# Layer norm sums of a pre-norm attention and FFN layer: chunk sums on VectorE in f32, and one product over the partitions of their two bf16 parts

## The chip, the cores and the metric

One Trainium2 chip, all 8 cores. Each core computes 1024 of the 8192 tokens with a full copy of the weights; no core talks to another. The metric is the device time of the slowest core in microseconds (us). The profile below is one execution, read on its slowest core, core 4.

## The reference

One transformer layer, f32 in and out, x of 8192 tokens by 2048 features:

```python
x = x + attn(layernorm(x))      # q, k, v, o projections 2048 x 2048; softmax over the 16 heads of one token
x = x + ffn(layernorm(x))       # silu(x Wg) * (x Wu), 2 of 4 kept, then Wd; hidden size 8192

def _layernorm(x, axis=-1, eps=1e-5):
    m = jnp.mean(x, axis=axis, keepdims=True)
    v = jnp.var(x, axis=axis, keepdims=True)
    return (x - m) / jnp.sqrt(v + eps)
```

## The kernel before

Activations lie with the features on the 128 partitions: 2048 features are 16 chunks (NCH), and the tokens are columns. So a layer norm needs the sums of x and of x squared over 16 chunks and over 128 partitions. A core's 1024 tokens are two halves of 512 (`hf`), and each half is 4 blocks of 128 tokens (`b` 0 to 3 and 4 to 7).

The dense work is a list BLOCKS of one output chunk each: 16 products of 128x128 weights with 512 columns into one of four PSUM banks `pd` (n % 4), L354 to L386. Kinds are v, q, k, o, g (gate), u (up), d (down). The order is: v, q, k of half 0; q, k, v of half 1 with o of half 0 put in before the last 8 v blocks; the FFN of half 0 with o of half 1 put in before its last 8 d blocks; the FFN of half 1. All engines walk this list in program order, each with its own hand-placed extra steps, and they meet by semaphores alone. An engine that waits holds up all that stands behind it.

**Layer norm 1** (functions `ln1_*`). Blocks 0 to 3 are done at the start, blocks 4 to 7 during the q blocks of half 0 (LN1_AT: after q block 1, 4, 9 and 12 on ScalarE and VectorE; the sums on TensorE one dense block later; the rest two later). Per token block: VectorE casts x to bf16 (`xbb`, L522), ScalarE squares it (`sqb`, L416), TensorE multiplies a matrix of 1/2048 with the 16 chunks of each (L307, L310: 32 products of 128 columns), which sums over chunks in PSUM and over partitions in the array. Then ScalarE squares the mean (L422), VectorE forms the variance (L531), ScalarE takes logarithm and exponential (L424, L428), and VectorE centres (L532) and scales (L536) into `act`. x of blocks 4 to 7 comes into two buffers `xsb`; blocks 6 and 7 are loaded once blocks 4 and 5 have been applied.

**Layer norm 2** (functions `ln2_*`). After each o block, VectorE adds bias and residual (L661), ScalarE writes a bf16 copy `xb2` (L487) and a bf16 square `sq2` (L489), and TensorE, two dense blocks later, multiplies the ones matrix with each (L317, L318: 2 products of 512 columns per chunk, 32 per half). After the last, `ln2_rstd` (ScalarE) and `ln2_apply` (VectorE, 32 instructions L547 and L553) make the normalised half. In half 1, d blocks of half 0 follow the o blocks; their bank is emptied by VectorE (L679), which stands behind `ln2_apply` in its queue.

Of the kernel before, what the change touches and what calls it, by code (L numbers as in the profile page):

```python
# [19 lines left out]
NCH = 16  # L20
# [58 lines left out]
def build_program():  # L79
# [20 lines left out]
    def place(name, cols, dt, at=None):  # L100
        size = cols * (4 if dt == F32 else 2)
        off = top[0] if at is None else at
        if at is None:
            top[0] += -(-size // 32) * 32
        return nc.alloc_sbuf_tensor_at(name, [128, cols], dt, offset=off)
# [13 lines left out]
    m2a = [place("m2a%d" % k, 128, F32, at=at_b + 16384 + 512 * k) for k in range(2)]  # L119
    vra = [place("vra%d" % k, 128, F32, at=at_b + 18432 + 512 * k) for k in range(2)]  # L120
    rsa = [place("rsa%d" % k, 128, BF16, at=at_b + 20480 + 256 * k) for k in range(2)]
    kd = [place("kd%d" % k, 2048, BF16) for k in range(2)]
    ws = [place("ws%d" % k, 2048, BF16) for k in range(NSLOT)]
    v4 = [place("v4%d" % k, 1024, BF16) for k in range(2)]
# [1 line left out]
    at_t = top[0]  # L126
    top[0] += 16384
    xsb = [place("xsb%d" % k, 2048, F32, at=at_t + 8192 * k) for k in range(2)]
    xb2 = [place("xb2%d" % k, 512, BF16, at=at_t + 1024 * k) for k in range(2)]
    sq2 = [place("sq2%d" % k, 512, BF16, at=at_t + 2048 + 1024 * k) for k in range(2)]  # L130
    m2b = place("m2b", 512, F32, at=at_t + 4096)
    vrb = place("vrb", 512, F32, at=at_t + 6144)
    rsb = place("rsb", 512, BF16, at=at_t + 8192)
    tcb = [place("tcb%d" % k, 512, BF16, at=at_t + 9216 + 1024 * k) for k in range(2)]
    gs = [place("gs%d" % k, 512, F32, at=at_t + 2048 * k) for k in range(2)]
    mabs = place("mabs", 2048, BF16, at=at_t + 4096)
    mhl = place("mhl", 2048, BF16, at=at_t + 8192)
# [25 lines left out]
    def sem(name):  # L163
        return stk.enter_context(nc.semaphore(name))
# [14 lines left out]
    a_lg, a_mx, a_sub, a_exp = sem("att_logits"), sem("att_max"), sem("att_shifted"), sem("att_exp")  # L179
    a_dv, a_bd, a_pv, a_sq = sem("att_weights_step"), sem("att_weights"), sem("att_values"), sem("att_square")  # L180
    a_ms, a_log, a_rs, a_ap = sem("att_meansq"), sem("att_log"), sem("att_rstd"), sem("att_applied")
    l2_x1, l2_xb, l2_sq, l2_mm = sem("ln2_x1"), sem("ln2_cast"), sem("ln2_square"), sem("ln2_sums")
    l2_m2, l2_var, l2_log, l2_rs = sem("ln2_mean2"), sem("ln2_var"), sem("ln2_log"), sem("ln2_rstd")
    l2_cen, l2_ap = sem("ln2_centred"), sem("ln2_applied")
    silu, hid, mk, msk, yad = sem("silu"), sem("hidden"), sem("mask_step"), sem("masked"), sem("y_added")
# [21 lines left out]
    def x1_chunk(hf, c):  # L207
        return x1[hf][:, :].rearrange("p (b c t) -> p c b t", b=4, c=NCH)[:, c]

    def ln1_banks(b):  # L210
        if b % 2 == 0:
            return lg[:, 0:128], lg[:, 512:640]
        return po[:, 0:128], pm[:, 0:128]
# [7 lines left out]
    with nc.Block("main") as blk:  # L221
# [75 lines left out]
        def _(e):  # L297
            def ln1_sums(b):
                mean, ex2 = ln1_banks(b)
                if b == 0:  # L300
                    e.wait_ge(c_in, 32)
                e.wait_ge(l1_cast, b + 1)
                e.wait_ge(l1_sq, b + 1)
                if b >= 2:
                    e.wait_ge(l1_ap, b - 1)
                for c in range(NCH):
                    e.matmul(mean, ones[:, 0:128], xbb[b % 2][:, 128 * c:128 * (c + 1)],  # L307
                             start=(c == 0), stop=(c == NCH - 1))
                for c in range(NCH):
                    ins = e.matmul(ex2, ones[:, 0:128], sqb[b % 2][:, 128 * c:128 * (c + 1)],  # L310
                                   start=(c == 0), stop=(c == NCH - 1))
                ins.then_inc(l1_mm, 1)

            def ln2_sums(hf, c):
                e.wait_ge(l2_xb, 16 * hf + c + 1)
                e.wait_ge(l2_sq, 16 * hf + c + 1)
                e.matmul(lg[:, 0:512], ones[:, 0:128], xb2[c % 2][:, :], start=(c == 0), stop=(c == NCH - 1))  # L317
                e.matmul(lg[:, 512:1024], ones[:, 0:128], sq2[c % 2][:, :], start=(c == 0), stop=(c == NCH - 1)  # L318
                         ).then_inc(l2_mm, 1)

            def logits(u):
                q = qt[u // 8]
# [67 lines left out]
            for n in range(NB):  # L390
                dense(n)
                if n < 2:
                    ln1_sums(n + 2)
                for b in (4, 5, 6, 7):
                    if n == LN1_AT[b] + 1:
                        ln1_sums(b)
                if n >= 2 and BLOCKS[n - 2][0] == "o":
                    ln2_sums(BLOCKS[n - 2][1], BLOCKS[n - 2][2])
                for u in range(16):
                    for k in range(2):  # L400
                        if n == BASE[u] + 5 + 2 * k:
                            mean_square(u, k)
                    for k in range(2):
                        if n == BASE[u] + 4 + 2 * k:
                            values(u, k)
                    if n == BASE[u]:
                        logits(u)
# [3 lines left out]
        def _(e):  # L411
            def ln1_square(b):
                e.wait_ge(x_in[b], 16)
                if b >= 2:
                    e.wait_ge(l1_mm, b - 1)
                e.activation(sqb[b % 2][:, :], xs_of(b), AF.Square).then_inc(l1_sq, 1)  # L416

            def ln1_rstd(b):
# [9 lines left out]
                e.activation(rsa[b % 2][:, :], vra[b % 2][:, :], AF.Exp, scale=-0.5).then_inc(l1_rs, 1)  # L428

            def ln2_rstd(hf):  # L430
                e.wait_ge(l2_mm, 16 * (hf + 1))
                e.activation(m2b[:, :], lg[:, 0:512], AF.Square).then_inc(l2_m2, 1)
                e.wait_ge(l2_var, hf + 1)
                e.activation(vrb[:, :], vrb[:, :], AF.Ln, bias=eps_col).then_inc(l2_log, 1)
                e.wait_ge(l2_log, hf + 1)
                e.activation(rsb[:, :], vrb[:, :], AF.Exp, scale=-0.5).then_inc(l2_rs, 1)
# [28 lines left out]
            for n, (kind, hf, i) in enumerate(BLOCKS):  # L465
# [17 lines left out]
                if kind == "o":  # L483
                    e.wait_ge(l2_x1, 16 * hf + i + 1)
                    if i >= 2:
                        e.wait_ge(l2_mm, 16 * hf + i - 1)
                    e.activation(xb2[i % 2][:, :].rearrange("p (b t) -> p b t", b=4), x1_chunk(hf, i), AF.Copy  # L487
                                 ).then_inc(l2_xb, 1)
                    e.activation(sq2[i % 2][:, :].rearrange("p (b t) -> p b t", b=4), x1_chunk(hf, i), AF.Square  # L489
                                 ).then_inc(l2_sq, 1)  # L490
                if kind == "g":
# [25 lines left out]
        def _(e):  # L517
            def ln1_cast(b):
# [2 lines left out]
                    e.wait_ge(l1_ap, b - 1)  # L521
                e.tensor_copy(xbb[b % 2][:, :], xs_of(b)).then_inc(l1_cast, 1)  # L522

            def ln1_apply(b):
                mean, ex2 = ln1_banks(b)
                xs = xs_of(b).rearrange("p (c t) -> p c t", c=NCH)
                tc = xbb[b % 2][:, :].rearrange("p (c t) -> p c t", c=NCH)
                e.wait_ge(l1_m2, b + 1)
                if b >= 2:
                    e.wait_ge(l1_rs, b - 1)  # L530
                e.tensor_tensor(vra[b % 2][:, :], ex2, m2a[b % 2][:, :], ALU.subtract).then_inc(l1_var, 1)  # L531
                e.tensor_tensor(tc, xs, mean.unsqueeze(1).to_broadcast([128, NCH, 128]), ALU.subtract  # L532
                                ).then_inc(l1_cen, 1)
                e.wait_ge(l1_cen, b + 1)
                e.wait_ge(l1_rs, b + 1)
                e.tensor_tensor(act_block(b), tc, rsa[b % 2][:, :].unsqueeze(1).to_broadcast([128, NCH, 128]),  # L536
                                ALU.mult).then_inc(l1_ap, 1)

            def ln2_apply(hf):
                e.wait_ge(l2_m2, hf + 1)  # L540
# [114 lines left out]
            for n, (kind, hf, i) in enumerate(BLOCKS):  # L655
                bank = pd[n % 4]
                if kind == "o":
                    e.wait_ge(blk_mm, n + 1)
                    if hf == 1 and i == 0:
                        e.wait_ge(xr_in, 64)  # L660
                    e.scalar_tensor_tensor(x1_chunk(hf, i), bank[:, :].rearrange("p (b t) -> p b t", b=4),  # L661
                                           cst[:, C_BO + i:C_BO + i + 1], x1_chunk(hf, i), ALU.add, ALU.add
                                           ).then_inc(l2_x1, 1)
                if kind == "u":
                    gi = 64 * hf + i
                    q, s = i // 16, i % 16
                    e.wait_ge(blk_mm, n + 1)
                    e.wait_ge(silu, gi + 1)
                    e.tensor_tensor(hid_chunk(q, s), gs[gi % 2][:, :], bank[:, :], ALU.mult  # L669
                                    ).then_inc(hid, 1)  # L670
                    if i % 4 == 3:
                        keep_two(hf, i)
# [10 lines left out]
                    ln2_apply(BLOCKS[n - 2][1])  # L683
                for b in (4, 5, 6, 7):
                    if n == LN1_AT[b]:
                        ln1_cast(b)
                    if n == LN1_AT[b] + 2:
                        ln1_apply(b)
                for u in range(16):
# [82 lines left out]
```

## Time and profile before

| | |
|---|---|
| median of 3 runs | 1941.87 us (1939.83 to 1941.96) |
| the profiled execution | 1940.39 us, span on core 4 1938.9 us |
| spans of the eight cores | 1935.6 to 1938.9 us |
| TensorE matmul busy | 1834.0 us, 95% of the span |
| VectorE, ScalarE, GpSimd busy | 664.4, 436.2, 74.8 us |
| chain that ended last | 86% TensorE, 5% VectorE, 4% issue, 3% ScalarE |
| mean granted TensorE clock, core 4 | 0.987 of full |

How to read it: the span is the time from the first to the last instruction of a core; the chain is followed back from the last instruction through what released each step. TensorE's busy share is read with care, since its products overlap; the start of one instruction to the start of the next tells more. The granted clock is the share of 2.4 GHz that the chip lets TensorE run at; 0.50 is 1.2 GHz.

### The profile page before, as it was taken

The page shows a single profiled execution, that of the slowest core. Times are in us where ns is not written, and L with a number is a line of the kernel's source. Part 1 is how long each engine was busy: PE and PEld are TensorE (multiplying, and loading weights), DVE is VectorE, ACT ScalarE, POOL GpSimd, SP SyncE. Part 2 cuts the span into 40 slices and gives each one's busy share as a digit, 9 for nine tenths or more (in the row PEclk, how much of TensorE's full clock was granted, in tenths as well). Part 3 has the DMA queues.
Part 4 walks back from the last instruction along what each step waited for, and adds up shares of the span by engine and source line. Part 5 has one row for each costly group of instructions (what it writes and reads, how often), then busy time and mean ns, then how long its engine had stood idle before and what let it go on. Part 6 is the DMA issues. An engine that isn't in the chain of part 4 may idle for free.

```text
span 1938.9 us, 25283 instructions; the slowest of 8 cores (1935.6 to 1938.9 us)
## 1 busy us (share of the span) xinstructions
PE 1834.0 (95%) x9514; PEld 844.8 (44%) x9696; DVE 664.4 (34%) x1000; ACT 436.2 (22%) x485; POOL 74.8 (4%) x124
## 2 busy tenths in 40 slices
PE   6999988999888889989999999899999999999999
PEld 3444443444333344434444444344444444444444
DVE  4020254323454545352323311433344224313411
ACT  3366676432223322231000002200000000000000
POOL 1100111001000000000000000000000000000000
PEclk9999999999989999999999999999999999999999
DMA  8764654355544445464545555455544455454445
GB/s 250 210 174 142 185 169 141 121 172 163 175 136 136 152 126 158 147 217 144 151 153 154 152 176 168 142 154 153 154 153 152 153 153 155 151 154 152 153 152 152
DMA packets 91221, 308.06 MB, mean 159 GB/s; under 512 B 10464, under 2 KB 18912, under 8 KB 89568
## 3 DMA queue, kind: packets, MB, share of 16 engines
q1 hardware_dynamic: 83328, 279.16, 47.1%
q0 software_dynamic: 7776, 27.27, 4.7%
q8 instruction: 81, 1.33, 0.3%
q14 instruction: 36, 0.29, 0.1%
HBM read 285.42 MB, written 12.58 MB: 154 GB/s over the span
## 4 chain that ended last, share of the span: by engine, by line
PE 86%; DVE 5%; issue 4%; ACT 3%; DMA 1%; SPq 0%; DVEq 0%; ACTq 0%; POOL 0%; POOLq 0%
PE pd L384 79%; PE pd L374 5%; DMA ws<-wv 1%; DVE act L593 1%; ACT pm L450 1%; PE po L344 1%; ACT rso L454 1%; DVE tcb L547 1%; ACT sqb L416 0%; PE lg L318 0%; DMA kd<-kA 0%; PE lg L317 0%; ACT L450 0%; PE lg L333 0%; ACT qA L481 0%
## 5 line engine op out<-in xcount | busy, mean ns | idle before, releaser
L384 PE MATMUL pd<-act,ws 128*128 128x512 bf16 x5507 | 1233.5, 382 | 8.8 <-issue 1.6
L384 PEld LDWEIGHTS pd<-act,ws 128*128 128x128 bf16 x5632 | 551.0, 98 | 668.0 <-issue 17.2
L384 PE MATMUL pd<-hid,ws 128*128 128x512 bf16 x2005 | 444.0, 381 | 11.3 <-DVE x1A L679 9.0
L384 PEld LDWEIGHTS pd<-hid,ws 128*128 128x128 bf16 x2048 | 200.3, 98 | 252.0 <-issue 12.3
L669 DVE TENSOR_TENSOR hid<-gs,pd 128x512 bf16<-128x512 f32 x128 | 87.9, 687 | 524.9 <-PE pd L384 524.5
L496 ACT ACTIVATE gs<-pd 128x512 f32<-128x512 f32 x128 | 76.4, 597 | 809.4 <-PE pd L384 796.5
L374 PE MATMUL pd<-ws,act 128*128 128x512 bf16 x499 | 112.1, 379 | 4.2 <-DVE act L536 2.2
L679 DVE TENSOR_TENSOR x1B<-x1B,pd 128x512 f32<-128x512 f32 x64 | 43.5, 687 | 151.6 <-PE pd L384 151.6
L679 DVE TENSOR_TENSOR x1A<-x1A,pd 128x512 f32<-128x512 f32 x64 | 43.1, 686 | 129.7 <-PE pd L384 128.9
L374 PEld LDWEIGHTS pd<-ws,act 128*128 128x128 bf16 x512 | 49.5, 98 | 63.2 <-issue 4.6
L344 PE MATMUL po<-bd,v 128*128 128x128 bf16 x128 | 13.5, 234 | 56.7 <-DVE act L593 42.8
L593 DVE TENSOR_TENSOR act<-po,rso 128x512 bf16<-128x512 f32 x32 | 32.3, 1009 | 90.9 <-ACT rso L454 90.9
L558 DVE TENSOR_REDUCE amx<-lg 128x32 f32<-128x1024 f32 x16 | 19.6, 1224 | 87.4 <-PE lg L333 87.4
L496 ACT ACT_TABLE_LOAD x23 | 29.5, 1283 | 57.6 <-PE pd L384 52.5
L481 ACT ACTIVATE kB<-pd 128x512 bf16<-128x512 f32 x16 | 37.4, 2338 | 21.4 <-PE pd L384 21.4
L481 ACT ACTIVATE qA<-pd 128x512 bf16<-128x512 f32 x16 | 37.6, 2349 | 19.8 <-PE pd L384 19.8
L481 ACT ACTIVATE qB<-pd 128x512 bf16<-128x512 f32 x16 | 37.4, 2338 | 19.8 <-PE pd L384 19.8
L481 ACT ACTIVATE kA<-pd 128x512 bf16<-128x512 f32 x16 | 37.3, 2333 | 17.6 <-PE pd L384 17.6
L487 ACT ACTIVATE xb<-x1B 128x512 bf16<-128x512 f32 x16 | 10.1, 630 | 130.2 <-DVE x1B L661 130.2
L344 PEld LDWEIGHTS po<-bd,v 128*128 128x128 bf16 x128 | 8.9, 102 | 68.0 <-issue 66.2
L475 ACT ACTIVATE vtk<-pd 128x512 bf16<-128x512 f32 x32 | 19.1, 596 | 75.7 <-PE pd L374 75.7
L446 ACT ACTIVATE sqo<-po 128x512 bf16<-128x512 f32 x32 | 23.1, 721 | 42.2 <-PE po L344 42.2
(95 smaller groups left out, 785.1 us busy)
## 6 DMA issues: line engine op xcount, KB each, us to landing
ws<-wg SPq DMA_DIRECT2D x128, 512.0 KB, 3.9
ws<-wu SPq DMA_DIRECT2D x128, 512.0 KB, 3.9
ws<-wd SPq DMA_DIRECT2D x128, 512.0 KB, 3.9
ws<-wv SPq DMA_DIRECT2D x32, 512.0 KB, 4.6
ws<-wq SPq DMA_DIRECT2D x32, 512.0 KB, 4.4
ws<-wk SPq DMA_DIRECT2D x32, 512.0 KB, 4.0
ws<-wo SPq DMA_DIRECT2D x32, 512.0 KB, 4.5
x1A<-x SPq DMA_DIRECT2D x4, 1024.0 KB, 14.3
```

What stands on the lines that cost most here:

```text
L344: ins = e.matmul(po[:, 128 * (g % 4):128 * (g % 4 + 1)], v4[u % 2][:, 128 * g:128 * (g + 1)], bd[u % 2][:, 128 * g:128 * (g + 1)], start=T ...
L374: ins = e.matmul(bank[:, :], act[hf][:, tok:tok + 128], w_slot(w)[:, 512 * (c % 4):512 * (c % 4 + 1)], start=(c == 0), stop=(c == NCH - 1))
L384: ins = e.matmul(bank[:, :], w_slot(w)[:, 128 * c:128 * (c + 1)], rhs, start=(c == 0), stop=(c == NCH - 1))
L446: e.activation(sqo[:, :], po[:, :], AF.Square).then_inc(a_sq, 1)
L450: e.activation(pm[:, :], pm[:, :], AF.Ln, bias=eps_col).then_inc(a_log, 1)
L454: e.activation(rso[:, :], pm[:, :], AF.Exp, scale=-0.5, bias=rms_col).then_inc(a_rs, 1)
L481: e.activation(dst[:, :].rearrange("p (t h) -> p h t", h=H)[:, i], pd[n % 4][:, :], AF.Copy).then_inc(qk_ev, 1)
L496: e.activation(gs[gi % 2][:, :], pd[n % 4][:, :], AF.Silu).then_inc(silu, 1)
L558: e.tensor_reduce(amx[:, :], l3, AX.X, ALU.max).then_inc(a_mx, 1)
L593: e.tensor_tensor(act[u // 8][:, :].rearrange("p (h t) -> p h t", h=H)[:, :, t0:t0 + 32], po[:, :].rearrange("p (t h) -> p h t", h=H), rso ...
L669: e.tensor_tensor(hid_chunk(q, s), gs[gi % 2][:, :], bank[:, :], ALU.mult).then_inc(hid, 1)
L679: e.tensor_tensor(x1_chunk(hf, co), x1_chunk(hf, co), bank[:, :].rearrange("p (b t) -> p b t", b=4), ALU.add).then_inc(yad, 1)
```

## The change

The sums over the 16 chunks move from TensorE to VectorE, and stay in f32. What is left is one sum over the partitions, for which the f32 value is split in a bf16 part and a bf16 rest, multiplied one after the other into the same bank.

Layer norm 1 is changed for blocks 4 to 7 alone: the cast of x and the 32 products go; VectorE reduces x and the squares over the chunks, with a view whose innermost step is one chunk (128 elements: 512 bytes in x, 256 in the squares), then makes the two parts, and TensorE does 2 products of 256 columns. Layer norm 2 is changed in both halves: the bf16 copy on ScalarE goes, and of TensorE's products 32 per half go and 4 come; VectorE adds x and the f32 square of every chunk to a running sum (`acc2`) behind L661, and splits it after the last chunk.

```diff
@@ tensor: ln1_sums, ln2_sums
+                if b >= 4:
+                    e.wait_ge(l1_red, 4 * (b - 3))
+                    e.wait_ge(l1_ap, b - 1)
+                    both = (lg, pm)[b % 2][:, 0:256]
+                    e.matmul(both, ones[:, 0:128], hla[0][:, :], start=True, stop=False)
+                    e.matmul(both, ones[:, 0:128], hla[1][:, :], start=False, stop=True).then_inc(l1_mm, 1)
+                    return
...
-            def ln2_sums(hf, c):
-                e.wait_ge(l2_xb, 16 * hf + c + 1)
-                e.wait_ge(l2_sq, 16 * hf + c + 1)
-                e.matmul(lg[:, 0:512], ones[:, 0:128], xb2[c % 2][:, :], start=(c == 0), stop=(c == NCH - 1))
-                e.matmul(lg[:, 512:1024], ones[:, 0:128], sq2[c % 2][:, :], start=(c == 0), stop=(c == NCH - 1)
-                         ).then_inc(l2_mm, 1)
+            def ln2_sums(hf):
+                e.wait_ge(l2_add, 34 * (hf + 1))
+                for k in range(2):
+                    bank = lg[:, 512 * k:512 * (k + 1)]
+                    e.matmul(bank, ones[:, 0:128], hl2[0][:, 512 * k:512 * (k + 1)], start=True, stop=False)
+                    ins = e.matmul(bank, ones[:, 0:128], hl2[1][:, 512 * k:512 * (k + 1)], start=False, stop=True)
+                ins.then_inc(l2_mm, 1)
...
-                if n >= 2 and BLOCKS[n - 2][0] == "o":
-                    ln2_sums(BLOCKS[n - 2][1], BLOCKS[n - 2][2])
+                if n >= 2 and BLOCKS[n - 2][0] == "o" and BLOCKS[n - 2][2] == NCH - 1:
+                    ln2_sums(BLOCKS[n - 2][1])
@@ scalar: the o blocks
-                        e.wait_ge(l2_mm, 16 * hf + i - 1)
-                    e.activation(xb2[i % 2][:, :].rearrange("p (b t) -> p b t", b=4), x1_chunk(hf, i), AF.Copy
-                                 ).then_inc(l2_xb, 1)
+                        e.wait_ge(l2_add, 34 * hf + 2 * (i - 1))
@@ vector: new functions
+            def ln1_reduce(b):
+                if b >= 5:
+                    e.wait_ge(l1_mm, b)
+                e.wait_ge(x_in[b], 16)
+                e.tensor_reduce(sma[:, 0:128], xs_of(b).rearrange("p (c t) -> p t c", c=NCH), AX.X, ALU.add
+                                ).then_inc(l1_red, 1)
+                e.wait_ge(l1_sq, b + 1)
+                e.tensor_reduce(sma[:, 128:256], sqb[b % 2][:, :].rearrange("p (c t) -> p t c", c=NCH), AX.X, ALU.add
+                                ).then_inc(l1_red, 1)
+                e.wait_ge(l1_red, 4 * (b - 4) + 2)
+                e.tensor_copy(hla[0][:, :], sma[:, :]).then_inc(l1_red, 1)
+                e.wait_ge(l1_red, 4 * (b - 4) + 3)
+                e.tensor_tensor(hla[1][:, :], sma[:, :], hla[0][:, :], ALU.subtract).then_inc(l1_red, 1)
...
+            def ln2_add(hf, c):
+                acc = acc2[:, 0:512].rearrange("p (b t) -> p b t", b=4)
+                e.wait_ge(l2_x1, 16 * hf + c + 1)
...
+                    e.tensor_tensor(acc, acc, x1_chunk(hf, c), ALU.add).then_inc(l2_add, 1)
...
+            def ln2_split(hf):
+                e.wait_ge(l2_add, 34 * hf + 32)
+                e.tensor_copy(hl2[0][:, :], acc2[:, :]).then_inc(l2_add, 1)
+                e.wait_ge(l2_add, 34 * hf + 33)
+                e.tensor_tensor(hl2[1][:, :], acc2[:, :], hl2[0][:, :], ALU.subtract).then_inc(l2_add, 1)
@@ vector: the walk over the blocks
+                    if i >= 1:
+                        ln2_add_square(hf, i - 1)
+                    ln2_add(hf, i)
+                    if i == NCH - 1:
+                        ln2_add_square(hf, i)
+                        ln2_split(hf)
...
                     if n == LN1_AT[b]:
-                        ln1_cast(b)
+                        ln1_reduce(b)
```

On TensorE, at q blocks 1 to 6 of half 0 before (`pd` is the bank of a dense block; `lg`, `po`, `pm` are banks that hold the sums of token blocks 4 and 5):

```order
L384 MATMUL pd<-act_43,ws_67 128x512 x16
L307 MATMUL lg<-xbb_53,ones_s 128x128 x16
L310 MATMUL lg<-sqb_55,ones_s 128x128 x16
L384 MATMUL pd<-act_43,ws_68 128x512 x16
L384 MATMUL pd<-act_43,ws_69 128x512 x16
L384 MATMUL pd<-act_43,ws_70 128x512 x16
L307 MATMUL po<-xbb_54,ones_s 128x128 x16
L310 MATMUL pm<-sqb_56,ones_s 128x128 x16
```

and now, at the same place:

```order
L399 MATMUL pd<-act_43,ws_70 128x512 x16
L313 MATMUL lg<-hla_64,ones_s 128x256
L314 MATMUL lg<-hla_65,ones_s 128x256
L399 MATMUL pd<-act_43,ws_71 128x512 x16
L399 MATMUL pd<-act_43,ws_72 128x512 x16
L399 MATMUL pd<-act_43,ws_73 128x512 x16
L313 MATMUL pm<-hla_64,ones_s 128x256
L314 MATMUL pm<-hla_65,ones_s 128x256
```

The sums stand between the same two dense blocks as before; only their number and their source changed. On VectorE, the rows from the end of token block 4 to token block 5 before:

```order
L531 TENSOR_TENSOR vra_59<-lg,m2a_57 128x128 [waits ln1_mean2,ln1_rstd]
L532 TENSOR_TENSOR xbb_53<-xsb_79,lg 128x2048
L536 TENSOR_TENSOR act_44<-xbb_53,rsa_61 128x16x128 [waits ln1_centred,ln1_rstd]
L522 CAST xbb_54<-xsb_80 128x2048 [waits x_in5,ln1_applied]
L531 TENSOR_TENSOR vra_60<-pm,m2a_58 128x128 [waits ln1_mean2,ln1_rstd]
```

and now:

```order
L563 TENSOR_TENSOR vra_59<-lg,m2a_57 128x128 [waits ln1_mean2,ln1_rstd]
L564 TENSOR_TENSOR xbb_53<-xsb_82,lg 128x2048
L568 TENSOR_TENSOR act_44<-xbb_53,rsa_61 128x16x128 [waits ln1_centred,ln1_rstd]
L546 TENSOR_REDUCE sma<-xsb_83 128x128 [waits ln1_sums,x_in5]
L549 TENSOR_REDUCE sma<-sqb_56 128x128 [waits ln1_square]
L552 CAST hla_64<-sma 128x256 [waits ln1_reduced]
L554 TENSOR_TENSOR hla_65<-sma,hla_64 128x256 [waits ln1_reduced]
L563 TENSOR_TENSOR vra_60<-pm,m2a_58 128x128 [waits ln1_mean2,ln1_rstd]
```

Where one cast stood behind block 4's last step, four instructions stand now, and TensorE's products of block 5 wait for the last of them.

## Rows read from the trace of the kernel before

**Rows 1.** Timeline: start us, us busy, engine, line, what; evictions of k blocks.

```profile
159.14 2.34 ACT L481 ACTIVATE kA<-pd 128x512 bf16<-128x512 f32 x1 [1.12 <-PE pd L384]
...
197.13 2.33 ACT L481 ACTIVATE kA<-pd 128x512 bf16<-128x512 f32 x1 [1.12 <-PE pd L384]
```

**Rows 2.** Timeline of TensorE over one o block with its sums.

```profile
391.88 3.62 PE L384 MATMUL pd<-act,ws 128*128 128x512 bf16 x16
...
395.33 0.38 PE L317 MATMUL lg<-xb,ones_s 128*128 128x512 bf16 x1
...
395.76 3.62 PE L384 MATMUL pd<-act,ws 128*128 128x512 bf16 x16
```

**Rows 3.** Timeline at layer norm 1, token blocks 4 to 7.

```profile
91.26 2.35 ACT L481 ACTIVATE qA<-pd 128x512 bf16<-128x512 f32 x1 [1.12 <-PE pd L384]
93.12 2.19 ACT L416 ACTIVATE sqb<-xsb 128x2048 bf16<-128x2048 f32 x1
...
95.55 1.05 PE L307 MATMUL lg<-xbb,ones_s 128*128 128x128 bf16 x16 [0.94 <-ACT sqb L416]
...
97.55 10.31 PE L384 MATMUL pd<-act,ws 128*128 128x512 bf16 x47
101.05 2.33 ACT L481 ACTIVATE qA<-pd 128x512 bf16<-128x512 f32 x1 [3.50 <-PE pd L384]
...
106.75 1.23 DVE L536 TENSOR_TENSOR act<-xbb,rsa 128x2048 bf16<-128x2048 bf16 x1 [0.17 <-DVE xbb L532]
...
109.56 1.05 PE L307 MATMUL po<-xbb,ones_s 128*128 128x128 bf16 x16 [1.70 <-ACT sqb L416]
...
111.56 17.21 PE L384 MATMUL pd<-act,ws 128*128 128x512 bf16 x78
...
129.71 1.05 PE L307 MATMUL lg<-xbb,ones_s 128*128 128x128 bf16 x16 [0.93 <-ACT sqb L416]
...
143.28 1.05 PE L307 MATMUL po<-xbb,ones_s 128*128 128x128 bf16 x16 [1.27 <-ACT sqb L416]
```

**Rows 4.** Groups by line and shape: busy us, mean ns of one; idle before.

```profile
L669 DVE TENSOR_TENSOR hid<-gs,pd 128x512 bf16<-128x512 f32 x128 | 87.9, 687 | 524.9 <-PE pd L384 524.5 <-issue 0.2
...
L481 ACT ACTIVATE qA<-pd 128x512 bf16<-128x512 f32 x16 | 37.6, 2349 | 19.8 <-PE pd L384 19.8
...
L593 DVE TENSOR_TENSOR act<-po,rso 128x512 bf16<-128x512 f32 x32 | 32.3, 1009 | 90.9 <-ACT rso L454 90.9
...
L558 DVE TENSOR_REDUCE amx<-lg 128x32 f32<-128x1024 f32 x16 | 19.6, 1224 | 87.4 <-PE lg L333 87.4
...
L661 DVE SCALAR_TENSOR_TENSOR x1B<-pd,cst_s,x1B 128x512 f32<-128x512 f32 x16 | 12.0, 751 | 48.8 <-PE pd L384 48.8
...
L522 DVE CAST xbb<-xsb 128x2048 bf16<-128x2048 f32 x4 | 4.9, 1221 | 0.2 <-DVE cm L653 0.2
L532 DVE TENSOR_TENSOR xbb<-x1A,po 128x2048 bf16<-128x2048 f32 x2 | 4.6, 2278 | 0.0
```

**Rows 5.** Timeline of TensorE around the first and last of six long waits.

```profile
514.41 0.58 PE L344 MATMUL po<-bd,v 128*128 128x128 bf16 x4 [4.62 <-DVE bd L587]
514.80 6.09 PE L384 MATMUL pd<-act,ws 128*128 128x512 bf16 x16
520.72 0.38 PE L352 MATMUL pm<-sqo,ones_s 128*128 128x512 bf16 x1
...
868.57 0.58 PE L344 MATMUL po<-bd,v 128*128 128x128 bf16 x4 [7.18 <-DVE act L593]
868.95 4.82 PE L384 MATMUL pd<-act,ws 128*128 128x512 bf16 x16
873.60 0.38 PE L352 MATMUL pm<-sqo,ones_s 128*128 128x512 bf16 x1
```

**Rows 6.** Stretch, us, TensorE busy, granted clock, DMA share, GB/s.

```profile
516.00:518.00 2.00, 2.00 (x6) 0.50 0.00 0
```

**Rows 7.** Timeline of TensorE at the d blocks behind layer norm 2.

```profile
1262.66 9.35 PE L384 MATMUL pd<-hid,ws 128*128 128x512 bf16 x31 [8.81 <-DVE x1A L679]
```

More of the change, by code:

```diff
@@ L121, in build_program @@
     rsa = [place("rsa%d" % k, 128, BF16, at=at_b + 20480 + 256 * k) for k in range(2)]
+    sma = place("sma", 256, F32, at=at_b + 21504)
+    hla = [place("hla%d" % k, 256, BF16, at=at_b + 22528 + 512 * k) for k in range(2)]
     kd = [place("kd%d" % k, 2048, BF16) for k in range(2)]
@@ L128, in build_program @@
     xsb = [place("xsb%d" % k, 2048, F32, at=at_t + 8192 * k) for k in range(2)]
[L129 to L134, printed above, removed]
+    sq2 = [place("sq2%d" % k, 512, F32, at=at_t + 2048 * k) for k in range(2)]
+    hl2 = [place("hl2%d" % k, 1024, BF16, at=at_t + 2048 * k) for k in range(2)]
+    acc2 = place("acc2", 1024, F32, at=at_t + 4096)
+    m2b = place("m2b", 512, F32, at=at_t + 8192)
+    vrb = place("vrb", 512, F32, at=at_t + 10240)
+    rsb = place("rsb", 512, BF16, at=at_t + 12288)
+    tcb = [place("tcb%d" % k, 512, BF16, at=at_t + 13312 + 1024 * k) for k in range(2)]
     gs = [place("gs%d" % k, 512, F32, at=at_t + 2048 * k) for k in range(2)]
@@ L181, in build_program @@
     a_ms, a_log, a_rs, a_ap = sem("att_meansq"), sem("att_log"), sem("att_rstd"), sem("att_applied")
-    l2_x1, l2_xb, l2_sq, l2_mm = sem("ln2_x1"), sem("ln2_cast"), sem("ln2_square"), sem("ln2_sums")
+    l2_x1, l2_sq, l2_add, l2_mm = sem("ln2_x1"), sem("ln2_square"), sem("ln2_added"), sem("ln2_sums")
+    l1_red = sem("ln1_reduced")
     l2_m2, l2_var, l2_log, l2_rs = sem("ln2_mean2"), sem("ln2_var"), sem("ln2_log"), sem("ln2_rstd")
@@ L210, in ln1_banks @@
     def ln1_banks(b):
+        if b >= 4:
+            bank = (lg, pm)[b % 2]
+            return bank[:, 0:128], bank[:, 128:256]
         if b % 2 == 0:
@@ L301, in ln1_sums @@
                     e.wait_ge(c_in, 32)
+                if b >= 4:
+                    e.wait_ge(l1_red, 4 * (b - 3))
[4 more added lines that the diff above has]
+                    return
                 e.wait_ge(l1_cast, b + 1)
@@ L415, in ln1_square @@
                     e.wait_ge(l1_mm, b - 1)
+                if b >= 6:
+                    e.wait_ge(l1_red, 4 * (b - 5))
                 e.activation(sqb[b % 2][:, :], xs_of(b), AF.Square).then_inc(l1_sq, 1)
@@ L430, in ln2_rstd @@
             def ln2_rstd(hf):
-                e.wait_ge(l2_mm, 16 * (hf + 1))
+                e.wait_ge(l2_mm, hf + 1)
                 e.activation(m2b[:, :], lg[:, 0:512], AF.Square).then_inc(l2_m2, 1)
@@ L485, in _ @@
                     if i >= 2:
-                        e.wait_ge(l2_mm, 16 * hf + i - 1)
-                    e.activation(xb2[i % 2][:, :].rearrange("p (b t) -> p b t", b=4), x1_chunk(hf, i), AF.Copy
-                                 ).then_inc(l2_xb, 1)
+                        e.wait_ge(l2_add, 34 * hf + 2 * (i - 1))
+                    if i < 2 and hf == 1:
+                        e.wait_ge(l2_mm, 1)
                     e.activation(sq2[i % 2][:, :].rearrange("p (b t) -> p b t", b=4), x1_chunk(hf, i), AF.Square
@@ L537, in ln1_apply, with ln2_add_square @@
                                 ALU.mult).then_inc(l1_ap, 1)
+            def ln2_add(hf, c):
+                acc = acc2[:, 0:512].rearrange("p (b t) -> p b t", b=4)
+                e.wait_ge(l2_x1, 16 * hf + c + 1)
+                if c == 0:
+                    e.tensor_copy(acc, x1_chunk(hf, c)).then_inc(l2_add, 1)
+                else:
+                    e.wait_ge(l2_add, 34 * hf + 2 * c)
+                    e.tensor_tensor(acc, acc, x1_chunk(hf, c), ALU.add).then_inc(l2_add, 1)
+            def ln2_add_square(hf, c):
+                acc = acc2[:, 512:1024]
+                e.wait_ge(l2_sq, 16 * hf + c + 1)
+                if c == 0:
+                    e.tensor_copy(acc, sq2[c % 2][:, :]).then_inc(l2_add, 1)
+                else:
+                    e.wait_ge(l2_add, 34 * hf + 2 * c)
+                    e.tensor_tensor(acc, acc, sq2[c % 2][:, :], ALU.add).then_inc(l2_add, 1)
+            def ln2_split(hf):
[3 more added lines that the diff above has]
+                e.tensor_tensor(hl2[1][:, :], acc2[:, :], hl2[0][:, :], ALU.subtract).then_inc(l2_add, 1)
             def ln2_apply(hf):
@@ L660, in _ @@
                         e.wait_ge(xr_in, 64)
+                        e.wait_ge(l2_ap, 16)
                     e.scalar_tensor_tensor(x1_chunk(hf, i), bank[:, :].rearrange("p (b t) -> p b t", b=4),
```

## The prediction, made before the run

> **What bounds the kernel now.** I read the shares of busy time and the chain that ended last first: TensorE holds 86% of the chain, so a product taken away is worth its time on TensorE wherever TensorE does not then stand and wait. Next I read the timeline at both places of the change. A dense block takes 3.453 us: the evictions of k blocks start at 159.14 and 197.13, eleven blocks apart [rows 1]. An o block with its two sums takes 395.76 - 391.88 = 3.88 us [rows 2], so one 512-column product costs (3.88 - 3.453)/2 = 0.215 us.
>
> At layer norm 1 the picture is another one. TensorE waits for ScalarE's square every time: 0.94, 1.70, 0.93 and 1.27 us [rows 3]. There TensorE is not the bound; the latency of a chain is: evict a q block, square, sums. Whatever lengthens that chain costs its full length, four times, and the reader should keep this apart from layer norm 2, where the sums run two blocks late and wait for nothing.
>
> **Layer norm 2: what goes.** 64 products of 512 columns become 8: 56 x 0.2155 = 12.1 us saved. VectorE gets, per o block, two additions of 512 f32 beside the residual: 0.75 + 2 x 0.69 = 2.13 us [rows 4], with L669's 687 ns as the price of an addition, under the 3.45 us of a block, so that it keeps up. After the last o block it must do the residual (from 0.3 us behind the block's end), three additions, a cast of 1024 and a subtraction of 1024. From L522 (1221 ns for 2048, so 0.16 us + 0.52 ns per element: 0.69 us) and from L532 and L669 (2278 ns and 687 ns: 0.16 us + 1.04 ns per element: 1.22 us) [rows 4], this is 0.3 + 0.75 + 3 x 0.69 + 0.69 + 1.22 + 0.3 for hand-overs = 5.3 us. TensorE comes to the sums two blocks, 6.9 us, after that same end. So the split is hidden with 1.6 us to spare. If it were not, every microsecond of it would be paid in half 1, where the wait of 8.81 us behind `ln2_apply` [rows 7] starts from those sums; as it is, that wait stays as it was. ScalarE's copy of 0.6 us per block goes, hidden already: nothing.
>
> **Layer norm 1: what comes.** The sum for token block b runs on VectorE as: reduce x (D), reduce the squares (D), cast 256 (0.29), subtract 256 (0.42), with about 0.1 us before each dependent one and 0.24 us to TensorE. The casts and the subtraction are priced by the same two lines as above.
>
> Block 4: the reduction of x is done long before. The square ends at 93.12 + 2.19 = 95.31 [rows 3]; then 0.1 + D + 0.1 + 0.29 + 0.1 + 0.42 + 0.24, so that TensorE starts its products at 96.56 + D and, after 0.25 us for two of 256 columns and the hand-over, the dense work at 96.8 + D, where it was 97.55. Cost: D - 0.75. Block 6 has the same shape (its wait was 0.93 against 0.94).
>
> Block 5: VectorE does this only behind block 4's last step, which ends at 106.75 + 1.23 = 107.98, that is 6.93 us after the eviction at 101.05 [rows 3]. Both reductions lie behind it: 6.93 + 2D + 1.25 + 0.25 = 8.43 + 2D, and the dense work restarted 111.56 - 101.05 = 10.51 after that eviction. Cost: 2D - 2.08. Block 7 has the same shape. Together 2 x (3D - 2.83) = 6D - 5.66.
>
> **The size of D** is not shown: no reduction of the trace reads with a step. From below: L558 reduces 1024 adjacent f32 in 1224 ns, so 2048 take 1.224 + 1.07 = 2.29 us, and L532 has 2.28 for 2048 [rows 4]. From above: L481, which moves 512 elements with a step of 16 on its write, takes 2349 ns [rows 4], 4.6 ns per element, so 9.4 us. Between them stands L593, on VectorE itself: its two inputs are viewed from (t h) to (h t), a step of 16 f32, and it takes 1009 ns where L669 takes 687: 0.63 ns more per element [rows 4]. It is the nearest row (same engine, stepped reads), so D = 2.29 + 2048 x 0.63 = 3.58 us, and the sum is 6 x 3.58 - 5.66 = 15.8 us. Both reductions are given this price, though the squares are bf16.
>
> Here the Trainium skill speaks against the change: Vector Engine (DVE) Microarchitecture Reference, section 5.2 Measured stream behaviour on trn2, has a port run at full rate only while consecutive elements come in runs of at least two adjacent 4-byte words, and gives 1.73 ns per column for one source that hops at every element. The trace agrees as far as it goes: L593 is (1009 - 157)/512 = 1.66 ns per element. By the page D is an estimated 0.15 + 2048 x 1.73 ns = 3.7 us and the whole change 0.7 us dearer than by the row.
>
> **The clock.** TensorE now waits, before the products, 96.56 + 3.58 - 94.61 = 5.5 us for blocks 4 and 6 (the dense block ended at 95.55 - 0.94), and for blocks 5 and 7 from 109.56 - 1.70 = 107.86 to 101.05 + 8.18 + 2D = 116.4, 8.5 us. The trace has six waits of 4.6 to 7.2 us in the attention of half 1, the first and the last in [rows 5]. The dense block behind the first takes 520.72 - 514.80 = 5.92 us, behind the last 873.60 - 868.95 = 4.65, where 3.45 is normal; inside the first of these blocks the granted clock is 0.50, the 1.2 GHz level [rows 6]. The six lose 1.2 to 2.7 us each, 1.86 in the mean. Four such waits: 7.4 us (4.8 to 10.7).
>
> **The sum.** -12.1 + 15.8 + 7.4 = +11.1 us. Against the profiled execution's 1940.4 that is 1951.5; the median of the runs stands 1.5 us above that execution, so 1953.0. With D from 3.2 to 4.2 and the clock from 4.8 to 10.7 the likeliest case alone spans 1948 to 1960.
>
> **Rivals.**
> - Steps cost nothing (D = 2.29). For it: the reductions read 32-bit words at one element per turn anyway, as L558 does; against it: L593. Layer norm 1 costs 6 x 2.29 - 5.66 = 8.1; the waits are 4.2 and 5.9 us, of which the two long ones surely lower the clock (3.7) and the short ones perhaps (7.4 in all). Net -0.3 to +3.4: 1941.6 to 1945.3. No change. Chance 0.2.
> - Steps cost nothing, and the clock stays up, since q blocks around it are dense and no attention step breaks them: 8.1 - 12.1 = -4.0, 1937.9, faster. It decides if the four waits together add less than 8.2 us, restarts at half clock included. Against it: all six waits over 4.6 us in the trace show the lower level after them. Chance 0.1.
> - Steps cost much more, since 128 elements is a wider hop than L593's 16: at D = 5 it is 24.3 + 7.4 - 12.1 = +19.6, 1961.5, and at the bound D = 9.4 it is +46, 1988. Chance 0.12.
> - The split of layer norm 2 is late: VectorE's 5.3 us would have to grow past 6.9. At 2 us over, some 4 us more in both halves at most: 1957. Chance 0.03.
>
> Forecast as given: 0.55.
>
> **Chances.** 0.2% is 3.9 us, about what a measurement of this kernel can tell from no change. Faster than 1938: the second rival, 0.1. Within: the first, and a thin edge of the forecast, 0.21. Slower: the rest, 0.69. The range leaves out most of the second rival and the far part of the third: 1940.5 to 1962.
>
> **What would show it.** Right: the two reductions (L546, L549) at about 3.6 us; TensorE's longest waits before L313 at 5.5 and 8.5 us by turns; granted clock 0.50 behind them; o blocks of 3.45 us with no wait at L332; the wait behind `ln2_apply` still 8.8 us. Wrong: reductions near 2.3 or over 5 us, or f32 and bf16 reductions of different length; a clock of 1.00 through 95 to 160 us; a wait of TensorE at L332. I would be most wrong if D is far from L593's rate, for it counts six times.

## The result

The changed kernel takes 1954.04 us (median of 10 runs, 1953.25 at the least) against 1942.34 us for the kernel before in the same sessions: ratio 1.0063, 95% interval 1.0052 to 1.0074, so 12.2 us slower (10.1 to 14.4) by that ratio. The forecast was 1953.0. The profiled execution took 1954.76 us with a span of 1953.2 us on core 4, 14.3 us over the span of before on the same core.

### The profile page after: what moved, and what is told of

It reads as the page before. It is cut to its first block, busy times and chain, and to the rows that moved or that the text cites. A ratio compares the mean times of both kernels' runs of the same rounds, so it can differ in the third digit from the quotient of the medians.

```text
span 1953.2 us, 25058 instructions; the slowest of 8 cores (1949.6 to 1953.2 us)
## 1 busy us (share of the span) xinstructions
PE 1825.6 (93%) x9339; PEld 836.5 (43%) x9520; DVE 735.5 (38%) x1080; ACT 420.3 (22%) x453; POOL 74.6 (4%) x124
## 4 chain that ended last, share of the span: by engine, by line
PE 86%; DVE 6%; issue 4%; ACT 3%; DMA 1%; SPq 0%; DVEq 0%; ACTq 0%
PE pd L399 79%; PE pd L389 5%; DMA ws<-wv 1%; DVE act L651 1%; ACT pm L467 1%; DVE sma L549 1%; PE po L359 1%; ACT rso L471 1%; DVE tcb L605 1%; DVE xbb L564 0%; ACT L467 0%; PE lg L348 0%; DVE bd L645 0%; ACT sqb L433 0%; DVE mabs L672 0%
## 5 line engine op out<-in xcount | busy, mean ns | idle before, releaser
L399 PEld LDWEIGHTS pd<-hid,ws 128*128 128x128 bf16 x2048 | 200.7, 98 | 252.0 <-issue 12.9
L506 ACT ACTIVATE sq<-x1B 128x512 f32<-128x512 f32 x16 | 10.1, 629 | 132.4 <-DVE x1B L720 132.4
L549 DVE TENSOR_REDUCE sma<-sqb 128x128 f32<-128x2048 bf16 x4 | 14.4, 3601 | 56.2 <-ACT sqb L433 56.2
```

Source lines behind the costliest of these rows:

```text
L399: ins = e.matmul(bank[:, :], w_slot(w)[:, 128 * c:128 * (c + 1)], rhs, start=(c == 0), stop=(c == NCH - 1))
L549: e.tensor_reduce(sma[:, 128:256], sqb[b % 2][:, :].rearrange("p (c t) -> p t c", c=NCH), AX.X, ALU.add).then_inc(l1_red, 1)
```

## The profile after

The page of the changed kernel, its first lines:

```profile
span 1953.2 us, 25058 instructions; the slowest of 8 cores (1949.6 to 1953.2 us)
...
PE 1825.6 (93%) x9339; PEld 836.5 (43%) x9520; DVE 735.5 (38%) x1080; ACT 420.3 (22%) x453; POOL 74.6 (4%) x124
```

TensorE has 8 us less to do and the span is 14 us longer: the loss lies in waits, and in time at the lower clock behind them. The two reductions, by source line (ns least, median and most; first and last start us):

```profile
L546 DVE TENSOR_REDUCE sma<-xsb x4: 3666/3678/3726, 40.3 to 159.4; 128x128 f32<-128x2048 f32 x4
```

```profile
L549 DVE TENSOR_REDUCE sma<-sqb x4: 3560/3600/3643, 95.9 to 163.0; 128x128 f32<-128x2048 bf16 x4
```

D is 3.68 us for x and 3.60 for the squares; the forecast had 3.58 from L593 [rows 4]. The timeline of layer norm 1, the answer to [rows 3]:

```profile
91.74 2.35 ACT L498 ACTIVATE qA<-pd 128x512 bf16<-128x512 f32 x1 [1.12 <-PE pd L399]
93.60 2.19 ACT L433 ACTIVATE sqb<-xsb 128x2048 bf16<-128x2048 f32 x1
...
95.89 3.64 DVE L549 TENSOR_REDUCE sma<-sqb 128x128 f32<-128x2048 bf16 x1 [51.86 <-ACT sqb L433]
99.63 0.29 DVE L552 CAST hla<-sma 128x256 bf16<-128x256 f32 x1
100.03 0.43 DVE L554 TENSOR_TENSOR hla<-sma,hla 128x256 bf16<-128x256 f32 x1
...
100.72 0.37 PE L313 MATMUL lg<-hla,ones_s 128*128 128x256 bf16 x1 [5.62 <-DVE hla L554]
...
101.10 12.12 PE L399 MATMUL pd<-act,ws 128*128 128x512 bf16 x47
...
106.41 2.34 ACT L498 ACTIVATE qA<-pd 128x512 bf16<-128x512 f32 x1 [8.36 <-PE pd L399]
...
111.68 1.22 DVE L568 TENSOR_TENSOR act<-xbb,rsa 128x2048 bf16<-128x2048 bf16 x1 [0.17 <-DVE xbb L564]
...
112.82 3.67 DVE L546 TENSOR_REDUCE sma<-xsb 128x128 f32<-128x2048 f32 x1
...
116.40 3.57 DVE L549 TENSOR_REDUCE sma<-sqb 128x128 f32<-128x2048 bf16 x1
...
121.15 0.37 PE L313 MATMUL pm<-hla,ones_s 128*128 128x256 bf16 x1 [7.94 <-DVE hla L554]
...
126.86 2.33 ACT L498 ACTIVATE qA<-pd 128x512 bf16<-128x512 f32 x1 [10.36 <-PE pd L399]
```

The reader is to see the chain in the order in which it was priced: square, reduction, cast, subtraction, product; and for the next token block both reductions behind L568. The waits are 5.62 and 7.94 us, and again 5.61 and 7.94 for the other two. From the restart at 101.10 to the eviction of that block at 106.41 pass 5.31 us, where [rows 3] have 101.05 - 97.55 = 3.50. TensorE's stretches of 2 us show the clock behind it (us, busy and count, granted clock, DMA share, GB/s):

```profile
94.00:96.00 2.00, 1.10 (x6) 1.00 0.92 297
...
98.00:100.00 2.00, 0.00 (x0) 0.50 0.70 283
100.00:102.00 2.00, 1.28 (x5) 0.50 0.03 8
102.00:104.00 2.00, 2.00 (x6) 0.50 0.00 0
104.00:106.00 2.00, 2.00 (x10) 0.92 0.00 0
106.00:108.00 2.00, 2.00 (x11) 1.00 0.31 98
```

It falls from 1.00 to 0.50 during the wait, with TensorE idle, and is back early in the stretch from 104 to 106 us, some 3 us after the restart. The four restarts lose 1.8, 1.8, 2.9 and 2.4 us, by the time from the products of the sums to the next eviction. Layer norm 2, in the half where it decides, around its sums:

```profile
1242.76 0.75 DVE L720 SCALAR_TENSOR_TENSOR x1B<-pd,cst_s,x1B 128x512 f32<-128x512 f32 x1 [1.31 <-PE pd L399]
...
1246.21 0.75 DVE L720 SCALAR_TENSOR_TENSOR x1B<-pd,cst_s,x1B 128x512 f32<-128x512 f32 x1 [1.31 <-PE pd L399]
...
1249.06 0.69 DVE L593 CAST hl<-acc 128x1024 bf16<-128x1024 f32 x1
1249.86 1.23 DVE L595 TENSOR_TENSOR hl<-acc,hl 128x1024 bf16<-128x1024 f32 x1
...
1252.85 0.38 PE L332 MATMUL lg<-hl,ones_s 128*128 128x512 bf16 x1
```

The o blocks come 1246.21 - 1242.76 = 3.45 us apart. The split ends at 1251.09, TensorE comes to it at 1252.85 and waits for nothing: 1.8 us to spare, where 1.6 was forecast. TensorE's waits in total (us, times, longest) hold the rest:

```profile
PE pm L313 <- DVE hla L554: 15.9, 2, 7.9
PE po L359 <- DVE bd L645: 14.6, 3, 5.0
...
PE lg L313 <- DVE hla L554: 11.2, 2, 5.6
PE pd L399 <- DVE x1A L744: 9.1, 2, 8.9
```

The wait behind `ln2_apply` is 8.9 us as it was 8.81 [rows 7]. The wait for `bd`, in the attention of half 1, has its longest at 5.0 us, where [rows 5] show 4.62; that was not forecast and comes back below.

**The ledger by stages**, from the starts of evictions and residuals in each trace, us. "Layer norm 1" is from the first q eviction of half 0 to the first o block of half 0; "layer norm 2" from the first o block to the first gate block in half 0, plus from the first o block to `ln2_rstd`'s logarithm in half 1; "half 0 FFN" from the first gate block to the first o block of half 1, with the attention of half 1 in it. In the sessions of the experiments many cores, of the kernel before too, had a lower mean clock (in the traces 0.81 for some 150 us of dense work, which cost 15 to 25 us each time), unequally often from kernel to kernel, so the ratios given below carry this, and spans and stages are those of the cores without it.

| kernel | cores | layer norm 1 | layer norm 2 | half 0 FFN | span, median |
|---|---|---|---|---|---|
| before | 8 | 294.6 to 297.0 | 159.3 | 696.1 to 699.3 | 1937.1 |
| after | 8 | 317.1 to 319.7 | 147.2 | 699.9 to 701.6 | 1951.4 |
| layer norm 2 alone | 4 | 294.6 to 296.8 | 147.2 | 699.6 to 701.4 | 1927.6 |
| layer norm 1 alone | 6 | 317.2 to 319.5 | 159.3 | 696.7 to 697.6 | 1959.7 |
| adjacent reductions | 2 | 308.8, 309.0 | 147.2 | 701.4, 701.5 | 1941.8 |
| kept busy | 2 | 310.8, 311.1 | 147.2 | 700.3, 700.4 | 1941.4 |
| late, VectorE sums | 6 | 282.4 to 282.8 | 147.2 | 700.0 to 701.3 | 1915.0 |
| late, chunk sums | 6 | 289.3 to 291.1 | 147.2 | 699.5 to 701.9 | 1922.4 |
| places only | 2 | 289.3, 289.8 | 159.3 | 696.7, 699.1 | 1929.9 |

So the change costs some 24 us at layer norm 1, gains 12.2 at layer norm 2, and costs 2 to 3 in a stage that it does not touch (medians of the eight cores: 295.1 to 318.9, and 698.4 to 701.1).

## The experiments

### Each half of the change alone

Layer norm 2 alone: layer norm 1 as before the change.

```diff
-                if b >= 4:
-                    e.wait_ge(l1_red, 4 * (b - 3))
...
-                    return
...
-                        ln1_reduce(b)
+                        ln1_cast(b)
```

> Layer norm 2 changed, layer norm 1 as before the change. My theory: 56 products of 0.2155 us go and nothing comes in their place, so about 1942.3 - 12.1 = 1930 us; o blocks 3.45 us apart; the wait behind ln2_apply stays at 8.8 us. Rival: part of the loss sits in layer norm 2 (VectorE's additions delay the residual, or the split is late): then the gain is well under 12 us, 1935 or more.

> The kernel with layer norm 2 alone changed, once more, for its time against the kernel before in a less disturbed session. The first one showed undisturbed cores at 1924 to 1928 us where the kernel before has 1936 to 1939, so -11 or -12 us, ratio 0.994; the rival (part of the loss sits in layer norm 2) wants under -7.

Measured: ratio 0.9821 (0.9727 to 0.9916) in the first session and 0.9917 (0.9884 to 0.995) in the second. Its spans and clocks by core:

```profile
core 0: 1945.8 us, clock 0.974
...
core 2: 1927.0 us, clock 0.987
core 3: 1928.3 us, clock 0.986
...
core 6: 1924.1 us, clock 0.988
core 7: 1928.2 us, clock 0.986
```

The four cores at 0.986 to 0.988 stand 9.5 us under the cores of before (medians 1927.6 and 1937.1). The stage of layer norm 2 gives all of its 12.2 us, which speaks for the theory; what is missing from 12 is for the most part in the FFN stage, +2 here (700.6 against 698.4), and not in the parts that the rival named.

Layer norm 1 alone is the kernel before with `ln1_reduce` and the two products of 256 columns.

```diff
+                if b >= 4:
+                    e.wait_ge(l1_red, 4 * (b - 3))
...
+                    return
...
-                        ln1_cast(b)
+                        ln1_reduce(b)
```

> Layer norm 1 changed for token blocks 4 to 7, layer norm 2 as before the change. My theory: the whole loss is here, four longer waits (+15.5) and four restarts at the lower clock (+9.3), so about 1942.3 + 24.8 = 1967 us. Rival: the two parts are not independent (the later start of all that follows, other clock drops in the attention), and the two halves of the change do not add up to the +12 us of the whole within 2 us.

Measured on six cores: median span 1959.7, +22.6 against before where +24.8 was expected, with waits of 7.9 to 8.0 and 5.6 to 5.7 us at the same places. There is no ratio of this kernel. The two halves add up to -9.5 + 22.6 = +13.1 where the whole has +14.3 between the profiles. They add up within 2 us, so the rival falls, and the FFN stage is at its old length (697) without the changed layer norm 2.

### The step of the reductions

```diff
-                e.tensor_reduce(sma[:, 0:128], xs_of(b).rearrange("p (c t) -> p t c", c=NCH), AX.X, ALU.add
+                e.tensor_reduce(sma[:, 0:128], xs_of(b).rearrange("p (t c) -> p t c", c=NCH), AX.X, ALU.add
...
-                e.tensor_reduce(sma[:, 128:256], sqb[b % 2][:, :].rearrange("p (c t) -> p t c", c=NCH), AX.X, ALU.add
+                e.tensor_reduce(sma[:, 128:256], sqb[b % 2][:, :].rearrange("p (t c) -> p t c", c=NCH), AX.X, ALU.add
```

> The changed kernel, but both reductions of layer norm 1 view the same 2048 elements with the 16 summed ones adjacent (so they sum other elements than layer norm 1 needs). My theory: the step is what costs, the reductions take 2.3 us instead of 3.6 to 3.7, and the chain shortens by 2 x 1.3 for two token blocks and 1.3 for the other two: 1954.0 - 7.8 = 1946 us, and lower by up to 4 more if the two shorter waits (4.3 us) no longer lower the clock. Rival: a reduction of 128 groups of 16 costs 3.6 us in any layout (a cost per group), and the time stays at 1954.

This kernel sums other elements than layer norm 1 needs, and as many. The same line on core 0, with the 16 summed elements side by side:

```profile
L546 DVE TENSOR_REDUCE sma<-xsb x4: 2277/2279/2286, 38.7 to 151.2; 128x128 f32<-128x2048 f32 x4
```

```profile
L549 DVE TENSOR_REDUCE sma<-sqb x4: 2276/2281/2286, 94.3 to 153.3; 128x128 f32<-128x2048 bf16 x4
```

2.28 us against 3.68 and 3.60: the step costs 1.32 to 1.40 us per reduction and the number of groups nothing, so the rival falls. The stage of layer norm 1 is 10 us shorter. 8.1 of these are the chain (three reductions per pair of token blocks, twice); the waits are now 4.4 and 5.3 us:

```profile
PE pm L313 <- DVE hla L554: 10.5, 2, 5.3
...
PE lg L313 <- DVE hla L554: 8.6, 2, 4.4
```

The clock still fell with the shortest wait, 4.25 us for token block 6, so of the "up to 4 more" of the expectation only some 2 us came, the 10 less the 8.1:

```profile
139.05 0.27 PE L313 MATMUL lg<-hla,ones_s 128*128 128x256 bf16 x1 [4.25 <-DVE hla L554]
```

```profile
140.00:142.00 2.00, 2.00 (x6) 0.50 0.00 0
```

By the median of its two cores the span is 1941.8, 9.6 us under the changed kernel's. The ratio to the kernel before is 1.0107 (1.0028 to 1.0187).

### The clock

```diff
                 if b >= 4:
+                    for _ in range((23, 34)[b % 2]):
+                        e.matmul(po[:, :], ones[:, 0:128], act[0][:, 0:512], start=True, stop=True)
                     e.wait_ge(l1_red, 4 * (b - 3))
```

> The changed kernel, with products nobody reads (23 or 34 of 512 columns into an idle bank) issued ahead of TensorE's wait for the split sums, a little less than the wait lasts. My theory: the waits are as long, but the granted clock stays at 1.00 and the four restarts lose nothing: 1954.0 - 9.3 = 1945 us. Rival: the dense block behind a wait is slow for another reason (weights or the bank late), or the clock falls anyway: no gain.

> The changed kernel with unread products ahead of TensorE's waits, once more, for its time. My theory: the four restarts at half clock are worth 9.3 us, so -9.3 + 12.2 = +2.9 us against the kernel before, ratio 1.0015. Rival (the clock costs little or nothing): 1.006 as the changed kernel.

The timeline of core 0, from the unread products to the eviction of the block behind them:

```profile
93.78 5.13 PE L311 MATMUL po<-act,ones_s 128*128 128x512 bf16 x23
...
99.65 0.27 PE L315 MATMUL lg<-hla,ones_s 128*128 128x256 bf16 x1 [0.74 <-DVE hla L556]
...
99.88 10.52 PE L401 MATMUL pd<-act,ws 128*128 128x512 bf16 x48
103.59 2.34 ACT L500 ACTIVATE qA<-pd 128x512 bf16<-128x512 f32 x1 [6.67 <-PE pd L401]
```

and its granted clock:

```profile
102.00:104.00 2.00, 2.00 (x11) 1.00 0.00 0
```

The chain is as long as in the changed kernel, TensorE's idle time is 0.74 us instead of 5.62, the clock stays at 1.00, and from restart to eviction pass 3.71 us instead of 5.31. The stage is 7.8 us shorter (318.9 to 311.1, medians of the eight cores), under the 9.3 of the expectation, which was taken from core 4, one of the dearer ones. What is left of the loss, 311.1 against 295.1 before, is 16.0 us, the chain alone. Neither session gave a ratio, so the time rests on the stage and on two cores at 1941.1 and 1941.7 us, 4.3 us over before where 2.9 was expected.

### The same sums at later places

```diff
-LN1_AT = {4: AT["q", 0, 0] + 1, 5: AT["q", 0, 0] + 4, 6: AT["q", 0, 0] + 9, 7: AT["q", 0, 0] + 12}
+LN1_AT = {4: AT["q", 0, 0] + 1, 5: AT["q", 0, 0] + 8, 6: AT["q", 0, 0] + 15, 7: AT["q", 0, 0] + 22}
...
-                    if n == LN1_AT[b] + 1:
+                    if n == LN1_AT[b] + 4:
...
-                    if n == LN1_AT[b] + 2:
+                    if n == LN1_AT[b] + 5:
```

The last pair stands in ScalarE's and in VectorE's walk. Three kernels have these places: the changed one, the one with layer norm 2 alone changed, and the one before.

> The changed kernel with layer norm 1 of token blocks 4 to 7 spread out: seven dense blocks between token blocks, TensorE's products four dense blocks behind the square's place instead of one, the scaling one block later. My theory: every chain (8.1 us at most from eviction to split) is over before TensorE comes to the products, so the four waits (27.1 us) and the four restarts at half clock go; layer norm 1 then costs 4 x 0.25 us. Against the kernel before: -12.1 (layer norm 2) - 12.7 (what layer norm 1 costs there, waits and 128 products) + 1 = -23.8, so a ratio of 0.9877. Rival: the steps are slow because ScalarE's eviction of the q blocks is in the way, or another wait opens later (the scaling late for the q blocks of half 1): 5 us or more of the waits remain.

> The late kernel once more, for its time beside the kernel before. From the stages of the first run (first q eviction to first o block 282.8 us against 294.6 to 297; the two stages of layer norm 2 -12.2; the FFN of half 0 +2.8 as in every kernel with the changed layer norm 2): -21 to -23 us, ratio 0.988 to 0.989. Rival: the ratio of 0.985 of the first session is the kernel's own, and the stages miss some 6 us.

> Layer norm 2 changed, layer norm 1 with the sums on TensorE as before the change, and the same late places as in the run with the changed sums. My theory: -12.1, and the four waits of the kernel before (4.8 us) go, while its 128 products of 128 columns stay (about 7.8 us): -16.9, ratio 0.9913, some 7 us slower than the same places with VectorE's sums. Rival: the products of 128 columns hide behind something and cost nothing: then both late kernels are alike.

> The kernel before with nothing changed but the places of layer norm 1 for token blocks 4 to 7 (seven dense blocks apart, the products four behind). My theory: only its four waits of 4.8 us go, the 128 products stay: ratio 0.9975, and the first q eviction to the first o block takes 290 us as in the late kernel with chunk sums. Rival: the placing alone gives all that the late kernel gained over the kernel with layer norm 2 alone changed (12 us, ratio 0.994).

The late kernel with VectorE's sums, core 3 of the second session:

```profile
94.86 3.74 DVE L549 TENSOR_REDUCE sma<-sqb 128x128 f32<-128x2048 bf16 x1 [51.93 <-ACT sqb L433]
...
99.11 0.43 DVE L554 TENSOR_TENSOR hla<-sma,hla 128x256 bf16<-128x256 f32 x1
...
104.26 0.27 PE L313 MATMUL lg<-hla,ones_s 128*128 128x256 bf16 x1
...
104.48 23.69 PE L399 MATMUL pd<-act,ws 128*128 128x512 bf16 x109
```

The split is ready at 99.54, the products run at 104.26 without a wait and take 0.22 us. With chunk sums at the same place (the kernel with places alone changed, core 4):

```profile
104.21 1.06 PE L307 MATMUL lg<-xbb,ones_s 128*128 128x128 bf16 x16
105.10 1.06 PE L310 MATMUL lg<-sqb,ones_s 128*128 128x128 bf16 x16
106.00 24.34 PE L384 MATMUL pd<-act,ws 128*128 128x512 bf16 x112
```

1.79 us without a wait. 4 x (1.79 - 0.22) = 6.3 us is what VectorE's sums are worth at layer norm 1 once nothing waits for them, and the spans of the two late kernels with the changed layer norm 2 differ by 7.4 (1922.4 and 1915.0). Ratios: late with VectorE's sums 0.9849 (0.9807 to 0.9892) and 0.982 (0.9694 to 0.9945); late with chunk sums 0.9883 (0.9854 to 0.9911). By the spans they are 22.1 and 14.7 us under the kernel before, and the places alone 7.2 (two cores, no ratio). For the first that is in the 21 to 23 us expected the second time, and the first expectation, 23.8, had left out the FFN of half 0; so had that of 16.9 for the chunk sums. For the places alone 4.8 was expected; the stage is at 289.5 us, as expected, and the rest is no more than two cores can tell. The rival of a ratio of 0.985 is not borne out by the stages: 12.5 us at layer norm 1 and 12.2 at layer norm 2, less some 2 in the FFN. The rival that the places alone give 12 us falls, as they give 5.2 between the two kernels with chunk sums and the changed layer norm 2 (1927.6 and 1922.4). The late kernel beats both kernels of this study.

## Why the prediction was right, point by point

**Layer norm 2, -12.1.** Measured -12.2 over the two halves, o blocks 3.45 us apart, no wait at L332, 1.8 us to spare before it. Right in mechanism and size.

**The size of D.** Taken from L593's extra 0.63 ns per element of stepped reading: 3.58 us, measured 3.60 and 3.68. The run with adjacent elements shows that the step is the cause. The step of 128 elements costs hardly more than L593's 16 (0.68 ns per element in f32 against 0.63), and bf16 at 256 bytes nearly as much as f32 at 512. The prediction's other estimate, 3.7 us, from the Trainium skill (Vector Engine (DVE) Microarchitecture Reference, section 5.2 Measured stream behaviour on trn2), agrees with the trace too.

**The chain.** Waits forecast at 5.5 and 8.5 us, measured 5.62 and 7.94. The second was mis-sized by 0.6 us: 6.93 us from eviction to the end of block 4's scaling held a delay of 0.4 us between L422 and L531 that the changed kernel does not have (106.41 to 112.90 is 6.49).

**The clock.** Forecast 7.4 us for four restarts; 9.0 on core 4 by the restarts, 7.8 by the run that kept TensorE busy. The waits of the attention were the right measure, and the rival in which the clock stays up is refuted: it fell even after 4.25 us. It can fall after less: on three of the eight cores of the kernel before (1, 4 and 5) it is at 0.50 for 3.4 us at 308 us, behind a wait of 1.6 us and 64 small products, which the other five cores have too, and this stage is 1 to 2 us longer there.

**The sum at layer norm 1.** Forecast 15.8 + 7.4 = 23.2; measured 16.0 + 7.8 = 23.8 in the medians of the cores.

**What the forecast did not have** is the FFN of half 0, put at nothing because the change has no instruction there, and measured at 2 to 3 us. On core 4, three of the attention's six waits are 0.35 us longer (4.98, 4.96 and 7.53 us for 4.62, 4.62 and 7.18), and the six restarts lose 12.9 us instead of 11.2; 1.1 + 1.7 = 2.8. The rows of the changed kernel ahead of the first of them, and below them those of the kernel before:

```profile
527.50 0.35 DVE L628 RECIPROCAL arc<-asm 128x32 f32<-128x32 f32 x1
528.31 0.19 DVE L630 TENSOR_TENSOR arm<-arc,cm 128x32 f32<-128x32 f32 x1 [0.46 <-DVE arc L628]
```

```profile
510.24 0.35 DVE L570 RECIPROCAL arc<-asm 128x32 f32<-128x32 f32 x1
510.70 0.19 DVE L572 TENSOR_TENSOR arm<-arc,cm 128x32 f32<-128x32 f32 x1
```

Between the two instructions lie 0.46 us now and 0.11 before. The longest wait for `bd` is 5.0 us in the traces of layer norm 2 alone, of the adjacent reductions, of the kept-busy and of the two late kernels with the changed layer norm 2, and 4.6 us in the three kernels whose layer norm 2 is as before.

The traces tell where these 0.35 us come from. Number VectorE's instructions in a trace from 0, with those that only wait for a semaphore counted in. Then look for the instructions that wait for nothing but the one ahead and still start 0.25 to 0.5 us later than the median of the same pair of lines. In all nine kernels and on every core each of them, or in one case the wait right before it, has a number of 59 plus a multiple of 128. The kernel before has three of them, at 187, 571 and 1979 of 2130 instructions; the changed one has seven of 2350, at 187, 571, 699, 1083, 1339, 1467 and 1723. Those at 571, 699 and 1083 start at 528.3, 623.1 and 878.1 us, each in the unbroken chain of VectorE's work that ends one of the three longer waits of TensorE. So the delay belongs to places in the stream of instructions, and the change, by adding instructions ahead, moved others onto such places. No run moved the stream alone, and why these places cost is open.

The other 1.7 us are argued and not shown: how much a restart loses differs from core to core (1.1 to 2.8 us), so a shift of what comes earlier can move it.

Between the profiles the total is +14.3, forecast +11.1; between the runs it is 12.2 against the 11.1. The 3 us that were missed are fewer than the spread given to the clock term (4.8 to 10.7 us) and did not change the direction. That 1953.0 lies 1.0 us from the measured median is in part luck: the sum was 3.3 us short of the difference between the profiled executions (1954.76 - 1940.39 = 14.4), and the 1.5 us added for the median of the runs was 2.2 too many, since the changed kernel's median stands 0.7 us below its profiled execution.

## What to carry to other kernels

Moving work off the bounding engine pays only where its consumer does not wait for it: the same change was worth +12 us of gain where the sums ran two blocks late and cost 24 us where they ended a chain that already made TensorE wait. Read the waits at each place first, and move the consumer back before lengthening the chain; by the spans of the cores that alone turned 14 us of loss into 22 of gain. Charge a new wait of TensorE with its restart too, here 1.1 to 2.9 us for waits of 4.25 to 8 us, and a stepped read on VectorE with some 0.65 ns per element. And look beyond the edited stage: instructions added to an engine can delay others far behind them, by 0.35 us each here.

## What the runs showed of the hardware

A reduction of 2048 elements in groups of 16 takes 2.28 us with adjacent elements, f32 or bf16, and 3.6 to 3.7 with a step of 128. TensorE's granted clock was at 0.50 after each wait of 4.25 us and more, and on three cores of the kernel before once behind a wait of 1.6 us; the products that nobody reads kept it at 1.00, and the restart after a long wait costs 1.1 to 2.9 us more than at full clock. In the traces of all nine kernels, VectorE's instructions with no wait for another engine were now and then 0.35 us late, and all of these stood at places 128 instructions, or a multiple of 128, apart.
